# One preln layer on eight cores: row sums move into the score banks, and the vector engine's program is reordered

## The chip, the cores and the metric

The kernel runs as one program on the eight cores of one Trainium2 chip. Each core works on one sequence of the batch of eight, with its own copy of all weights, and no core talks to another. The metric is device microseconds of the slowest core. A core has five engines with queues of their own: TensorE (PE in the profile, its weight loads as PEld), VectorE (DVE), ScalarE (ACT), GpSimd (POOL) and SyncE (SP). Each runs its list of instructions in order, and they wait for one another by semaphores that count up.

## The reference, cut to what matters

```python
x = L0_attn_x                                   # [8, 2048, 4096] float32
h = (x - mean) / sqrt(var + 1e-5)               # layer norm without weights
q, k, v = h @ Wq, h @ Wk, h @ Wv                # 32 query heads, 8 key/value heads of 128
q, k = rope(q), rope(k)
attn = softmax(where(causal, q k^T / sqrt(128), -inf))
x = x + (attn v) @ Wo
h = layer norm of x
logits = h @ Wr.T                               # 4 experts, top 2, softmax over those
mid = einsum(h, A)                              # rank 16 for each expert
x = x + sum_e gates[e] * (mid[e] @ B[e].T)      # scale 4
```

## The kernel before

All matmuls are bfloat16, 128 rows by up to 512 columns, but for a few small ones in float32. Tokens are handled in four groups of 512 (called g). XT holds the normalised input transposed. PSUM has eight banks, ps0 to ps7, and a matmul's result fills one at most.

**First phase.** For 16 tiles of 128 tokens, the input is normalised (ScalarE and GpSimd), transposed on TensorE (L353) and copied to XT. Between the transposes TensorE runs the first three projections (`first_phase`, L369): the keys, the values and the queries of head 0, 32 matmuls for each group of tokens. A projection `p` goes to bank `p % 2` and is copied out by ScalarE (`evacuate`, L603). A projection of values is then transposed on TensorE (`turn_values`, L379) and copied to VV by VectorE (`values_out_of_psum`, L730). `projection` waits at its first matmul until bank `p % 2` is free, so for `p = 12` it waits for the values of projection 10, which are `v = 3`. For the last group `first_phase` issues `turn_values(3)` after position 84 of 96. A projection of keys or queries is rotated (`rotate`, three VectorE instructions, L742, L745 and L749) with a copy whose halves are swapped by two DMAs of SyncE (`swap`, L966 and L967). There are two SWP buffers, so the swap of rotation `r` waits for rotation `r - 2`. VectorE runs rotations 0 to 5, then `values_out_of_psum(3)`, then rotations 6 and 7, and only then enters the loop over slots.

**Slots.** The rest is an order written out by hand. A slot is one projection matmul of TensorE. 5760 slots (`SLOTS_QKV`) are the other 45 projections (L369), 4096 more the output projection (L443, `output_projection`), 32 for each of its 128 blocks `o`. All engines loop over the same slots. Attention goes in 1280 ticks, placed among the slots by `tick_slots`, which gives each a due slot (`DUE`) by a cost, by the time its head is ready (36 slots after the projection's last), and at least two or three slots after the tick before. A tile is one head and one group of 512 queries, and has `4 + 4g` ticks of 128 keys each. The four first ticks of a tile are on the diagonal and work on 512, 384, 256 and 128 columns. In the slot of tick `n`:

- TensorE (`attention_tick`) issues the score matmul of tick `n` (L398), the matmul with the values for tick `n - 3` (L414, called PV here), and, if tick `n - 5` was a tile's last, that tile's row sums (L425, a matmul of ones with the summed exponentials ACB).
- ScalarE takes the exponential of tick `n` (L615), and for a tile whose last tick is `n - 6` the logarithm (L622) and the exponential (L625) that give RI, the inverse of the sums.
- VectorE (`tick`) masks the diagonal block (L759) and adds the exponentials up (L765 to L780), and for a tile whose last tick is `n - 7` runs `divide` (L788), which writes AO from the PV bank and RI. In the kernel before, `divide` stands behind `tick(n)`.
- SyncE stores AO (`store_attention`, L972).

**Banks.** Banks 2 to 4 are the ring of scores (`SBANK`): a score waits for the exponential of the tick three before (`SPREV`). Banks 5 to 7 are shared by PV and row sums, in turn: PV of a tile is in bank `5 + 2 tile % 3`, its row sums in bank `5 + (2 tile + 1) % 3`. So the row sums of a tile wait for the division of the tile before (`s_norm`), and the first PV of a tile waits for the logarithm of the tile two before (`s_ln`). From tick `OFIRST` = 1216 on, where the output projection begins, the ring has banks 3 and 4 alone, as bank 2 takes the low-rank matmul of the second part.

**Second part.** For each block `o`, VectorE adds the residual at its last slot (`residual`, L795), ScalarE makes a bfloat16 copy HB and the square (`stream_copies`, L636, L647), and TensorE multiplies HB by the low-rank weights sixteen slots into the next block (`low_rank_in`, L458). After 32 blocks of a quarter, in block `o % 32 == 0`, the quarter's routing is computed: `turn_low_rank` on TensorE (L476, L479), `gates` on VectorE at slot 24 of that block (a chain of eighteen small steps, L833 to L870, each waiting for the one before), with `gate_functions` on ScalarE at slot 26 (L657, L660, L663), which waits in the middle for the eleventh of these steps. The result is transposed by `turn_gated` (L488) six slots into block `o % 32 == 2` and used by `low_rank_out` (L502). The last quarter does the same behind the last block.

## Time and profile before

| | us |
|---|---|
| median of three timed runs | 3236.97 |
| lowest and highest of them | 3005.52 and 3340.2 |
| the profiled execution, its own time | 2997.89 |
| its span on the slowest core (core 2) | 2996.3 |
| spans of all eight cores | 2982.6 to 2996.3 |
| TensorE busy on core 2 | 2856.0 |
| VectorE busy | 1563.3 |
| ScalarE busy | 1266.3 |
| GpSimd busy | 222.1 |
| mean granted clock of TensorE, eight cores | 0.982 to 0.988 |

The profile is of one execution, and its own time is the one to set a sum against. The span is from the first to the last instruction of the slowest core. Matmuls are pipelined: one of 512 columns is shown with about 380 ns, but they follow one another more closely than that, so that TensorE's busy time is not time at its peak, and a short pause does not show as idle. "Releaser" in a row is what ended a wait by its semaphore. The granted clock is the share of 2.4 GHz that TensorE was given.

### The profile page before, as it was taken

What the parts mean: (1) busy time and instruction counts of PE and PEld (TensorE: products, weight loads), DVE (VectorE), ACT (ScalarE), POOL (GpSimd) and SP (SyncE); (2) the same over time, 40 slices, a digit from 0 to 9 for tenths busy, and PEclk for the clock granted to TensorE, in tenths of its full rate; (3) what the DMA queues carried; (4) which work ended last, traced back from release to release, by engine and by line L of the source; (5) the groups of instructions that cost most, each with busy time, mean ns of one, the idle gap of its engine ahead of it and who ended that gap; (6) DMA issues with size and microseconds to landing.
All of it is one profiled execution on the core that took longest, in us unless ns stands there. A gap on an engine that the chain in (4) does not pass through costs nothing.

```text
span 2996.3 us, 54781 instructions; the slowest of 8 cores (2982.6 to 2996.3 us)
## 1 busy us (share of the span) xinstructions
PE 2856.0 (95%) x13952; PEld 1324.4 (44%) x13952; DVE 1563.3 (52%) x3138; ACT 1266.3 (42%) x2133; POOL 222.1 (7%) x278
## 2 busy tenths in 40 slices
PE   4899999999999999999999999999999999999996
PEld 2444444444444444444444444444444444444442
DVE  6746666666656656656656666643323213313313
ACT  4735555555555555555555555533311111111110
POOL 4610000000000000000000000000000000000000
PEclk7999999999999999999999999999999999999996
DMA  9633334433434434433321222354659968967954
GB/s 269 225 80 78 75 72 78 78 68 72 81 66 80 80 71 80 80 73 72 74 45 38 51 45 49 99 168 162 210 191 245 251 220 210 239 245 193 247 190 125
DMA packets 109741, 380.17 MB, mean 127 GB/s; under 512 B 16400, under 2 KB 53392, under 8 KB 81424
## 3 DMA queue, kind: packets, MB, share of 16 engines
q1 hardware_dynamic: 87664, 253.93, 28.8%
q0 software_dynamic: 19488, 118.55, 19.6%
q10 hardware_dynamic: 2304, 4.20, 0.5%
q8 instruction: 142, 2.33, 0.3%
q14 instruction: 143, 1.17, 0.1%
HBM read 390.28 MB, written 83.89 MB: 158 GB/s over the span
## 4 chain that ended last, share of the span: by engine, by line
PE 87%; DVE 4%; DMA 3%; issue 3%; ACT 2%; DVEq 0%; SPq 0%; POOL 0%; ACTq 0%; POOLq 0%
PE ps L369 40%; PE ps L443 29%; PE ps L398 7%; PE ps L414 7%; DMA XF<-x 2%; PE ps L425 1%; ACT E L615 1%; PE ps L458 1%; DVE AO L788 1%; DMA W<-wos 1%; PE ps L353 1%; PE ps L502 1%; DVE E L759 0%; DVE ACC L780 0%; DMA SWP<-QT 0%
## 5 line engine op out<-in xcount | busy, mean ns | idle before, releaser
L369 PE MATMUL ps<-XT,W 128*128 128x512 bf16 x6144 | 1544.6, 380 | 6.4 <-DVE VV L730 6.3
L615 ACT ACTIVATE E<-ps,CV 128x512 bf16<-128x512 f32 (+3 forms) x1280 | 791.5, 621 | 850.2 <-PE ps L398 526.4
L443 PE MATMUL ps<-AOT,W 128*128 128x512 bf16 x4096 | 931.7, 381 | 6.5 <-DMA W<-wos 5.4
L369 PEld LDWEIGHTS ps<-XT,W 128*128 128x128 bf16 x6144 | 594.2, 98 | 647.0 <-issue 14.8
L780 DVE TENSOR_TENSOR ACC<-ACC,E 128x512 f32<-128x512 f32 (+3 forms) x1024 | 618.4, 604 | 497.7 <-ACT E L615 428.4
L443 PEld LDWEIGHTS ps<-AOT,W 128*128 128x128 bf16 x4096 | 397.3, 98 | 488.3 <-issue 27.2
L398 PE MATMUL ps<-QT,KT 128*128 128x512 bf16 (+3 forms) x1280 | 444.5, 347 | 6.8 <-DVE QT L749 6.6
L414 PE MATMUL ps<-E,VV 128*128 128x512 bf16 (+3 forms) x1280 | 444.4, 347 | 1.9 <-ACT RI L622 1.6
L636 ACT ACTIVATE HB<-HT 128x512 bf16<-128x512 f32 x128 | 80.6, 629 | 674.2 <-DVE HT L795 674.2
L795 DVE TENSOR_TENSOR HT<-ps,HT 128x512 f32<-128x512 f32 x128 | 88.4, 691 | 352.5 <-PE ps L443 352.3
L759 DVE TENSOR_TENSOR E<-E,TRI 128x128 bf16<-128x128 bf16 x512 | 114.1, 223 | 165.6 <-ACT E L615 158.3
L398 PEld LDWEIGHTS ps<-QT,KT 128*128 128x128 bf16 x1280 | 125.3, 98 | 160.7 <-issue 11.8
L414 PEld LDWEIGHTS ps<-E,VV 128*128 128x128 bf16 x1280 | 125.2, 98 | 155.3 <-issue 6.5
L882 DVE TENSOR_TENSOR HT<-ps,HT 128x512 f32<-128x512 f32 x128 | 85.2, 685 | 124.4 <-PE ps L502 124.4
L1104 POOL DMA_DIRECT2D HT<-xt x128 | 68.7, 537 | 948.8 <-DVE HT L795 679.7
L803 DVE TENSOR_TENSOR SSQ<-SSQ,SQ 128x512 f32<-128x512 f32 x124 | 85.1, 687 | 76.4 <-ACT SQ L647 76.4
L742 DVE TENSOR_TENSOR SWP<-SWP,TAB 128x512 bf16<-128x512 bf16 x160 | 109.5, 684 | 21.7 <-DMA SWP<-QT 15.4
L1074 POOL DMA_DIRECT2D W<-w x48 | 27.1, 565 | 1073.7 <-DMA SWP<-QT 725.0
L353 PE MATMUL ps<-IDEN,XN 128*128 128x128 bf16 x512 | 46.1, 247 | 56.4 <-ACT XN L573 50.0
L1115 POOL TENSOR_SCALAR XN<-XF,AGG,RSTD 128x512 bf16<-128x512 f32 (+1 forms) x32 | 93.3, 2924 | 62.8 <-ACT RSTD L560 62.8
L603 ACT ACTIVATE QT<-ps 128x512 bf16<-128x512 f32 x128 | 75.9, 593 | 41.9 <-PE ps L369 39.2
L777 DVE TENSOR_TENSOR ACB<-ACC,E 128x512 bf16<-128x512 f32 x96 | 66.2, 689 | 52.0 <-ACT E L615 52.0
(79 smaller groups left out, 1151.8 us busy)
## 6 DMA issues: line engine op xcount, KB each, us to landing
W<-wos SPq DMA_DIRECT2D x128, 1024.0 KB, 6.7
W<-w POOLq DMA_DIRECT2D x48, 1024.0 KB, 9.4
XF<-x SPq DMA_DIRECT2D x32, 1024.0 KB, 8.7
wos<-wo POOLq DMA_DIRECT2D x64, 512.0 KB, 5.5
HT<-xt POOLq DMA_DIRECT2D x128, 256.0 KB, 7.0
out<-HT SPq DMA_DIRECT2D x112, 256.0 KB, 8.0
SWP<-QT SPq DMA_DIRECT2D x256, 64.0 KB, 2.0
aos<-AO SPq DMA_DIRECT2D x128, 128.0 KB, 1.7
```

The costliest lines, as they stand in the source:

```text
L369: ins = nc.tensor.matmul(PS[p % 2][:, 0:512], W[wb][:, c * 128:(c + 1) * 128], x_tokens(g, c), start=(c == 0), stop=(c == 31))
L398: nc.tensor.matmul(PS[SBANK[n]][:, off:512], KT[k % 2][:, i * 128:(i + 1) * 128], QT[(h % 2) * 4 + g][:, off:512], start=True, stop=True). ...
L414: nc.tensor.matmul(PS[5 + (2 * tile) % 3][:, off:512], VV[k % 2][:, i * 128:(i + 1) * 128], E[m % 6][:, off:512], start=(i == 4 * g), stop ...
L443: ins = nc.tensor.matmul(PS[p % 2][:, 0:512], W[wb][:, c * 128:(c + 1) * 128], AOT[q % 2][:, c * 512:(c + 1) * 512], start=(c == 0), stop= ...
L615: nc.scalar.activation(E[n % 6][:, off:512], PS[SBANK[n]][:, off:512], AF.Exp, bias=CV[:, 2:3], scale=SCL).then_inc(s_exp, 1)
L742: nc.vector.tensor_tensor(w, w, TAB[:, g * 1024 + 512:(g + 1) * 1024], OP.mult).then_inc(s_rc, 1)
L759: nc.vector.tensor_tensor(et[:, off:off + 128], et[:, off:off + 128], TRI[:, :], OP.mult).then_inc(s_mask, 1)
L780: nc.vector.tensor_tensor(acc[:, off:512], acc[:, off:512], et[:, off:512], OP.add).then_inc(s_add, 1)
L795: nc.vector.tensor_tensor(slot[:, :], PS[(192 + o) % 2][:, 0:512], slot[:, :], OP.add).then_inc(s_oev, 1)
L803: nc.vector.tensor_tensor(SSQ[q % 2][:, :], SSQ[q % 2][:, :], SQ[j % 2][:, :], OP.add).then_inc(s_ssq, 1)
L882: nc.vector.tensor_tensor(slot[:, :], PS[4 + k % 4][:, 0:512], slot[:, :], OP.add).then_inc(s_dadd, 1)
L1115: nc.gpsimd.tensor_scalar(XN[p][:, a:b], XF[s][:, a:b], AGG[p][:, 0:1], RSTD[p][:, 0:1], OP.subtract, OP.mult).then_inc(s_nb, 1)
```

## The change

Five things are changed, and the instructions stay the same in number and size.

1. **Row sums in the ring.** Scores and row sums are now dealt to banks 2 to 4 together, in the order in which TensorE issues them. `SBANK` and `RBANK` name the bank, `SPREV` and `RPREV` what held it before, and `ring_free` waits for that: for the exponential of a score, or for the logarithm of a tile's sums. Banks 5 to 7 hold PV alone, so that the first PV of a tile waits for the division of the tile three before, and the row sums no longer wait for a division. The first `low_rank_in` also waits for the logarithm of the last sums in bank 2.
2. **Division first.** VectorE runs `divide` ahead of `tick(n)` and its mask.
3. **Values of the first phase.** `turn_values(3)` comes after position 70 instead of 84.
4. **Rotations.** VectorE runs rotations 0 to 3, then `values_out_of_psum(3)`. The twelve instructions of rotations 4 to 7 stand in slots 0, 4, ... 44, behind that slot's ticks.
5. **Gates.** `gates` is cut in two. The first five steps stay at slot 24 of block `o % 32 == 0`; the other thirteen come at slot 2 of the next block, behind the residual of the first. ScalarE's third function moves to slot 4 of that block (`gate_exponentials`), behind its HB copy. Behind the last block the order is as before.

The diff:

```diff
--- before.py
+++ after.py
@@ -124,11 +124,25 @@
 for n in range(NTICK, NTICK + 8):
     TICKS_AT.setdefault(DUE[-1] + 4 * (n - NTICK + 1), []).append(n)
 OFIRST = min(n for n in range(NTICK) if DUE[n] >= SLOTS_QKV)
-SBANK = [2 + n % 3 if n < OFIRST else 3 + n % 2 for n in range(NTICK)]
-SPREV = [max([m for m in range(max(0, n - 4), n) if SBANK[m] == SBANK[n]], default=None)
-         for n in range(NTICK)]
+
+
+SBANK, RBANK, SPREV, RPREV = {}, {}, {}, {}
+held = {}
+for n in range(NTICK + 6):
+    if n < NTICK:
+        k = len(SBANK) + len(RBANK)
+        SBANK[n] = 2 + k % 3 if n < OFIRST else 3 + k % 2
+        SPREV[n] = held.get(SBANK[n])
+        held[SBANK[n]] = ("score", n)
+    if 0 <= n - 5 < NTICK and LAST_TICK[TICKS[n - 5][0]] == n - 5:
+        tile = TICKS[n - 5][0]
+        k = len(SBANK) + len(RBANK)
+        RBANK[tile] = 2 + k % 3 if n < OFIRST else 3 + k % 2
+        RPREV[tile] = held.get(RBANK[tile])
+        held[RBANK[tile]] = ("sums", tile)
 assert DUE[LAST_TICK[121] + 7] < SLOTS_QKV + 16
 LAST_BANK2 = max(n for n in range(NTICK) if SBANK[n] == 2)
+LAST_SUMS2 = max(t for t in range(NTILE) if RBANK[t] == 2)
 for h in range(2, 32):
     for g in range(4):
         assert DUE[LAST_TICK[TILE_OF[(h - 2, g)]]] < end_slot(pu_of(U_OF[("Q", h)], g)), (h, g)
@@ -382,8 +396,13 @@
 
         def first_phase(g, pos):
             projection(pos // 32, g, pos % 32)
-            if pos == 64 + 20:
+            if pos == (64 + 20 if g < 3 else 64 + 6):
                 turn_values(g)
+
+        def ring_free(before):
+            if before is not None:
+                kind, i = before
+                e.wait_ge(s_exp if kind == "score" else s_ln, i + 1)
 
         def attention_tick(n):
             if n < NTICK:
@@ -393,8 +412,7 @@
                 off = tick_off(n)
                 e.wait_ge(s_rope, rope_ready("Q", h, g))
                 e.wait_ge(s_rope, rope_ready("K", k, i // 4))
-                if SPREV[n] is not None:
-                    e.wait_ge(s_exp, SPREV[n] + 1)
+                ring_free(SPREV[n])
                 nc.tensor.matmul(PS[SBANK[n]][:, off:512],
                                  KT[k % 2][:, i * 128:(i + 1) * 128],
                                  QT[(h % 2) * 4 + g][:, off:512],
@@ -405,13 +423,13 @@
                 h, g = TILES[tile]
                 k = h // 4
                 off = tick_off(m)
-                if i == 4 * g and tile >= 2:
-                    e.wait_ge(s_ln, tile - 1)
+                if i == 4 * g and tile >= 3:
+                    e.wait_ge(s_norm, tile - 2)
                 e.wait_ge(s_exp, m + 1)
                 if tick_diag(m):
                     e.wait_ge(s_mask, MASKS[m + 1])
                 e.wait_ge(s_vte, 4 * k + i // 4 + 1)
-                nc.tensor.matmul(PS[5 + (2 * tile) % 3][:, off:512],
+                nc.tensor.matmul(PS[5 + tile % 3][:, off:512],
                                  VV[k % 2][:, i * 128:(i + 1) * 128],
                                  E[m % 6][:, off:512],
                                  start=(i == 4 * g), stop=(m == LAST_TICK[tile])
@@ -420,9 +438,8 @@
             if 0 <= r < NTICK and LAST_TICK[TICKS[r][0]] == r:
                 tile = TICKS[r][0]
                 e.wait_ge(s_acb, tile + 1)
-                if tile >= 1:
-                    e.wait_ge(s_norm, tile)
-                nc.tensor.matmul(PS[5 + (2 * tile + 1) % 3][:, 0:512], ONES[:, :],
+                ring_free(RPREV[tile])
+                nc.tensor.matmul(PS[RBANK[tile]][:, 0:512], ONES[:, :],
                                  ACB[tile % 2][:, :], start=True, stop=True
                                  ).then_inc(s_rs, 1)
 
@@ -451,6 +468,7 @@
             if o == 0:
                 e.wait_ge(s_awr, 16)
                 e.wait_ge(s_exp, LAST_BANK2 + 1)
+                e.wait_ge(s_ln, LAST_SUMS2 + 1)
             if j == 0 and q > 0:
                 e.wait_ge(s_mt, q)
             e.wait_ge(s_hb, o + 1)
@@ -619,7 +637,7 @@
             e.wait_ge(s_rs, tile + 1)
             if tile >= 1:
                 e.wait_ge(s_norm, tile)
-            nc.scalar.activation(RI[:, :], PS[5 + (2 * tile + 1) % 3][:, 0:512], AF.Ln
+            nc.scalar.activation(RI[:, :], PS[RBANK[tile]][:, 0:512], AF.Ln
                                  ).then_inc(s_ln, 1)
             e.wait_ge(s_ln, tile + 1)
             nc.scalar.activation(RI[:, :], RI[:, :], AF.Exp, scale=-1.0).then_inc(s_ri, 1)
@@ -659,6 +677,8 @@
             e.wait_ge(s_ga, 3 * q + 1)
             nc.scalar.activation(SM[:, 20:24], SM[:, 16:20], AF.Exp,
                                  scale=CV[:, 1:2]).then_inc(s_ga, 1)
+
+        def gate_exponentials(q):
             e.wait_ge(s_g, 17 * q + 11)
             nc.scalar.activation(SM[:, 96:112], SM[:, 80:96], AF.Exp).then_inc(s_ga, 1)
 
@@ -704,10 +724,13 @@
                 low_rank_out_of_psum(o // 32 - 1)
             if o >= 32 and o % 32 == 0 and c == 26:
                 gate_functions(o // 32 - 1)
+            if o >= 32 and o % 32 == 1 and c == 4:
+                gate_exponentials(o // 32 - 1)
             if o >= 32 and o % 32 == 2 and c == 7:
                 gated_out_of_psum(o // 32 - 1)
         low_rank_out_of_psum(3)
         gate_functions(3)
+        gate_exponentials(3)
         gated_out_of_psum(3)
         for k in range(97, 128, 2):
             store_odd(k)
@@ -785,7 +808,7 @@
             e.wait_ge(s_pv, LAST_TICK[tile] + 1)
             if tile >= 2:
                 e.wait_ge(s_aos[tile % 2], 16 * (tile // 2))
-            nc.vector.tensor_tensor(AO[tile % 2][:, :], PS[5 + (2 * tile) % 3][:, 0:512],
+            nc.vector.tensor_tensor(AO[tile % 2][:, :], PS[5 + tile % 3][:, 0:512],
                                     RI[:, :], OP.mult).then_inc(s_norm, 1)
 
         def residual(o):
@@ -803,8 +826,8 @@
             nc.vector.tensor_tensor(SSQ[q % 2][:, :], SSQ[q % 2][:, :], SQ[j % 2][:, :],
                                     OP.add).then_inc(s_ssq, 1)
 
-        def gates(q):
-            step = [17 * q]
+        def gates(q, part):
+            step = [17 * q + (5 if part else 0)]
 
             def done(ins):
                 ins.then_inc(s_g, 1)
@@ -825,6 +848,10 @@
             def over_experts(a):
                 return a.unsqueeze(2).to_broadcast([128, 4, 4])
 
+            if part == 1:
+                gates_by_router(q, done, ms, md, r4, lg, eq, l2, dl, ex, mk, m1, m2,
+                                per_tile, over_experts)
+                return
             e.wait_ge(s_t, q + 1)
             if q == 0:
                 e.wait_ge(s_sam, 1)
@@ -842,6 +869,9 @@
                                                      SM[:, t:t + 1], ms[:, t, 0:68],
                                                      OP.mult, OP.add)
             done(ins)
+
+        def gates_by_router(q, done, ms, md, r4, lg, eq, l2, dl, ex, mk, m1, m2,
+                            per_tile, over_experts):
             e.wait_ge(s_ga, 3 * q + 2)
             done(nc.vector.tensor_tensor(per_tile(lg), md[:, :, 64:68], over_experts(r4),
                                          OP.mult))
@@ -920,21 +950,20 @@
                                         OP.mult, OP.add).then_inc(s_st, 1)
         place_tokens(15)
         values_out_of_psum(2)
-        for r in range(6):
+        for r in range(4):
             for part in range(3):
                 rotate(r, part)
         values_out_of_psum(3)
-        for r in range(6, 8):
-            for part in range(3):
-                rotate(r, part)
         e.wait_ge(s_con, 32)
         for slot in range(SLOTS):
             for n in TICKS_AT.get(slot, ()):
-                if n < NTICK:
-                    tick(n)
                 m = n - 7
                 if 0 <= m < NTICK and LAST_TICK[TICKS[m][0]] == m:
                     divide(TICKS[m][0])
+                if n < NTICK:
+                    tick(n)
+            if slot < 48 and slot % 4 == 0:
+                rotate(4 + slot // 12, slot // 4 % 3)
             back = 12 + (slot - 31) // 32
             if slot % 32 == 15 and 12 <= back - 0 < 192 + 1 and back - 0 in V_OF and slot > 32:
                 values_out_of_psum(V_OF[back])
@@ -947,11 +976,14 @@
                 if c == 14 and o > 0 and (o - 1) % 32 > 0:
                     square_sum(o - 1)
                 if o >= 32 and o % 32 == 0 and c == 24:
-                    gates(o // 32 - 1)
+                    gates(o // 32 - 1, 0)
+                if o >= 32 and o % 32 == 1 and c == 2:
+                    gates(o // 32 - 1, 1)
                 if o >= 32 and 2 <= o % 32 < 18 and c in (13, 14):
                     add_delta(32 * (o // 32 - 1) + 2 * (o % 32 - 2) + c - 13)
         square_sum(127)
-        gates(3)
+        gates(3, 0)
+        gates(3, 1)
         for k in range(96, 128):
             add_delta(k)
 
```

## Rows read from the trace of the kernel before

**Rows 1.** Windows: us, busy us of PE, PEld, DVE, ACT, POOL, clock, DMA, GB/s.

```profile
175.00:1965.00 1790.00, 1747.77 (x8503) 813.67 (x8502) 1137.07 (x2363) 969.96 (x1644) 59.11 (x113) 1.00 0.35 70
```

**Rows 2.** Waits of TensorE, core 2: us in total, times, longest us.

```profile
PE ps L425 <- DVE AO L788: 27.1, 31, 1.8
PE ps L458 <- ACT HB L636: 10.1, 4, 2.9
PE ps L398 <- DVE QT L749: 6.6, 6, 1.8
PE ps L369 <- DVE VV L730: 6.3, 1, 6.3
PE ps L443 <- DMA W<-wos: 5.4, 3, 4.4
PE ps L414 <- ACT RI L622: 1.6, 3, 0.5
```

**Rows 3.** The same view, core 5.

```profile
PE ps L369 <- DVE VV L730: 9.3, 1, 9.3
```

**Rows 4.** Chain that ended last: start us, us, what.

```profile
2363.04 6.91 PE ps L443 x32
```

**Rows 5.** Timeline, 1412 to 1416 us: start, us, engine, line, instruction, idle before.

```profile
1412.44 0.59 ACT L622 ACTIVATE RI<-ps 128x512 f32<-128x512 f32 x1
1413.12 0.63 ACT L625 ACTIVATE RI<-RI 128x512 f32<-128x512 f32 x1
1413.59 0.22 PE L398 MATMUL ps<-QT,KT 128*128 128x128 bf16 x1
...
1414.21 0.23 DVE L759 TENSOR_TENSOR E<-E,TRI 128x128 bf16<-128x128 bf16 x1 [0.37 <-ACT E L615]
...
1414.95 0.68 DVE L788 TENSOR_TENSOR AO<-ps,RI 128x512 bf16<-128x512 f32 x1
...
1415.78 0.38 PE L425 MATMUL ps<-ACB,ONES 128*128 128x512 bf16 x1 [0.73 <-DVE AO L788]
```

**Rows 6.** Timeline, where a score follows the logarithm most closely, 1590 us.

```profile
1590.37 0.59 ACT L622 ACTIVATE RI<-ps 128x512 f32<-128x512 f32 x1
...
1590.66 0.22 PE L398 MATMUL ps<-QT,KT 128*128 128x128 bf16 x1
...
1591.42 0.38 PE L414 MATMUL ps<-E,VV 128*128 128x512 bf16 x1 [0.54 <-ACT RI L622]
```

**Rows 7.** Timeline, a score that waits for its rotated queries, 1598 us.

```profile
1598.42 0.68 DVE L788 TENSOR_TENSOR AO<-ps,RI 128x512 bf16<-128x512 f32 x1
...
1601.60 0.38 PE L398 MATMUL ps<-QT,KT 128*128 128x512 bf16 x1 [1.51 <-DVE QT L749]
```

**Rows 8.** Timeline, end of the first phase, rows of ACT, DVE and PE.

```profile
178.68 0.60 ACT L603 ACTIVATE VTS<-ps 128x512 bf16<-128x512 f32 x1 [6.37 <-PE ps L369]
...
183.32 0.69 DVE L742 TENSOR_TENSOR SWP<-SWP,TAB 128x512 bf16<-128x512 bf16 x1 [7.48 <-DMA SWP<-QT]
...
184.72 0.42 DVE L749 TENSOR_TENSOR QT<-QT,SWP 128x512 bf16<-128x512 bf16 x1
...
191.44 0.42 DVE L730 COPY VV<-ps 128x512 bf16<-128x512 bf16 x1
...
182.90 0.39 PE L379 MATMUL ps<-IDEN,VTS 128*128 128x128 bf16 x4
...
192.01 4.00 PE L369 MATMUL ps<-XT,W 128*128 128x512 bf16 x9 [6.35 <-DVE VV L730]
```

**Rows 9.** Timeline, routing of the first quarter, DVE and PE.

```profile
2234.15 0.18 DVE L846 TENSOR_TENSOR SM<-MD,SM 128x16 f32<-128x16 f32 x1 [0.17 <-DVE MD L841]
...
2238.10 0.68 DVE L795 TENSOR_TENSOR HT<-ps,HT 128x512 f32<-128x512 f32 x1
...
2239.70 0.38 PE L458 MATMUL ps<-HB,AWR 128*69 128x512 bf16 x1 [2.88 <-ACT HB L636]
2239.92 2.34 PE L443 MATMUL ps<-AOT,W 128*128 128x512 bf16 x7
```


## The prediction

> **What bounds the kernel now.** I read the windows first. From 175 to 1965 us, the stretch of projections with attention, TensorE is busy for 1747.8 of 1790 us at a granted clock of 1.00 [rows 1]; VectorE is busy for 1137 and ScalarE for 970. So TensorE sets the time, and the other engines matter only where TensorE waits for them. The chain of waits then gives the pace: 32 matmuls of 512 columns in 6.91 us, 0.216 us each [rows 4]. No matmul is added or taken away, so only pauses can be gained.
>
> The list of TensorE's waits names them [rows 2]: 27.1 us in 31 pauses ahead of row sums, for a division; 10.1 us for HB; 6.6 us for rotated queries; 6.3 us for the values of the first phase; 5.4 us for output weights; 1.6 us for a logarithm. A pause is understated there. A matmul is shown with 0.38 us but the next one starts 0.216 us behind it, so idle time begins to count 0.16 us late, and each pause costs 0.16 us more than it shows. Only the timelines tell which of the waits each edit reaches.
>
> **Row sums in the ring, division first.** In the ordinary case the row sums of a tile with g = 0 start at 1415.78 us, right behind the division of the tile before, which ran from 1414.95 to 1415.63; TensorE was idle for 0.73 us [rows 5]. That tile has four ticks only, so its sums come just when the division of its predecessor is due. This is what the 31 waits are: 27.1 + 31 x 0.16 = 32.1 us. In the new kernel this wait is gone. What remains is the wait for the exponential that held the bank, and with three banks dealt in turn that is the score of two ticks before. The mask of that tick starts at 1414.21 [rows 5], so its exponential was done by then, and the sums would want to go at 1415.78 - 0.90 = 1414.88. No wait is left, with over half a microsecond to spare.
>
> The edit adds waits too. The third score behind each row sum now waits for the logarithm of these sums instead of for an exponential. Queued behind that score on TensorE are its own PV matmul and every projection matmul, so a late logarithm stops everything. In the ordinary case the logarithm ends at 1412.44 + 0.59 = 1413.03 and the score started at 1413.59 [rows 5]. A release takes 0.15 us to show (division's end to sums, 1415.63 to 1415.78). That leaves 0.41 us, and the pause that is removed comes behind this score, so it doesn't eat into the margin. In the closest case, three tiles late in the stretch, the logarithm ends at 1590.96 and the score started at 1590.66 [rows 6]. There the score will wait until 1591.1, 0.45 us. But the PV matmul behind it stood at 1591.42 because it waited for the same logarithm, 0.54 us idle, and this wait goes. The three such waits cost 1.6 + 0.5 = 2.1 us and the new ones 1.35 us.
>
> The division ahead of the mask costs VectorE nothing: RI is there at 1413.12 + 0.63 = 1413.75, the mask waits for an exponential until 1414.21 [rows 5], and so 0.46 of the division's 0.68 us fall into idle time. The mask comes at most 0.2 us later, and the matmul that needs it is three ticks away. It brings something elsewhere. A score waits 1.51 us for rotated queries, and the division at 1598.42 stands right ahead of that rotation on VectorE [rows 7]. Ahead of its tick it would have filled a wait for an exponential, and the rotation ends 0.6 us earlier. I count three of the six waits at 0.6 us: 1.8 us. The other part of these 6.6 us stays, since it hangs on the order of the projections.
>
> Sum of this part: 32.1 + 2.1 - 1.35 + 1.8 = 34.7 us. Bounds: 28 us, if a fifth of the pauses comes back a tick later as a wait for masks, and 37 us if all rotation waits halve. I take 34.
>
> **Values and rotations of the first phase.** TensorE stands from 185.66 to 192.01, 6.35 us, because the copy of values (191.44) stands behind rotation 5 on VectorE, which waited for its swapped half [rows 8]. The nine matmuls behind the pause take 4.00 us instead of 9 x 0.216 + 0.16 = 2.11. That is the lower clock level: 0.42 us is the pace at 1.2 GHz, twice that at 2.4 GHz, and the engine had been idle for 6.35 us before. The pause is worth 6.35 + 0.16 + 1.89 = 8.4 us. In the new order the copy comes behind rotation 3, which ends at 184.72 + 0.42 = 185.14, so it ends at about 185.5, just when the last matmul of the phase is out. The transposes come 14 matmuls earlier, at 182.90 - 3.02 = 179.88, and their input was there at 178.68 + 0.60 = 179.28. No wait is added.
>
> Moved in its place: ten instructions of VectorE (0.4 to 0.7 us, 6 us together), four DMAs of SyncE and their waits, into 44 slots with ten ticks. SyncE has nothing else to issue there. On VectorE the masks of ticks 0 to 9 queue behind the rotations, and the swap of rotation 6 is issued later than before, as it waits for rotation 4. In the first phase one swap took long enough for VectorE to idle 7.48 us [rows 8]. Should that happen in the slots, PV matmuls wait as long as VectorE does. The cost is between 0 and 7.5 us. The long swap fell among the first phase's own loads, which are over by then, so I take 0.9, nearer to nothing. Core 5 had 9.3 us of the same wait [rows 3]. Its rotation 3 is also late, and some 2 us stay there, which makes the cores more alike rather than the slowest worse. Gain: 7.5 us, bounds 1 and 8.4.
>
> **Gates in two parts.** The residual of block 32 runs at 2238.10, behind thirteen steps of the routing that began at 2234.15, and so HB and with it `low_rank_in` come late: 2.88 us idle at 2239.70 [rows 9]. This occurs for three of the four waits for HB; the fourth is behind the last block, where the order stays. 3 x (2.88 + 0.16) = 9.1 us, less 0.3 because the middle one is shorter (the whole row has 10.1 us for four): 8.8 us. Seven matmuls behind the pause take 2.34 us instead of 1.67: 0.67 us for the clock, three times 2.0. With the second part behind the residual, its thirteen steps (3.95 us) run from about 2237.5 to 2241.5. They are needed by the transposes that stand 39 slots behind block 32's end, 8.4 us after it. So 4 us of cover remain, also with ScalarE's step in the middle behind its two copies of 1.2 us. Gain: 10.8 us, bounds 8.8 (the lower clock comes from the small float32 matmuls and stays) and 12.
>
> **The change to the output projection.** TensorE waits 4.4 us of its 5.4 for the weights of block 1 [rows 2], a load that SyncE issues behind a store of AO. An earlier division brings store and load forward by about a microsecond more than TensorE itself. I take 1.2 us, bounds 0 and 5.
>
> **Sum.** 34 + 7.5 + 10.8 + 1.2 = 53.5 us. Against the profiled execution, 2997.89 us, that gives 2944 us, a ratio of 0.982. Its span was 2996.3, so 1.6 us lie around it and stay. The three timed runs have a median of 3236.97 us and a lowest of 3005.52. My number is for an execution like the profiled one, and its own time is within 0.3% of that lowest one. The bounds added up give 38 to 62 us.
>
> A rule bears on this from outside the sum. The granted clock is 1.00 throughout the dense stretch with eight cores at work [rows 1]. The Trainium skill ("TensorE: Matmul & The Clock Gate", Part 1) says that a peak-current limiter takes a die to 13/16 of the clock once three of its cores run dense matmuls. By that rule the stretch would already run at 0.81, which this trace contradicts. A denser kernel might come nearer to it.
>
> **Rivals.**
> 1. *The pause moves.* PV matmuls wait for masks or exponentials that the pauses for division used to cover. Then a third of the 34 us stays, and the time is 2944 + 22 = 2966. For it: 31 pauses of 0.9 us are also breathing space for VectorE. Against it: VectorE is busy only 64% of the stretch [rows 1], and the mask at 1414.21 is used three ticks later. Chance 0.16.
> 2. *More than the sum.* The weights of block 1 come in time (5.4 us), the rotation waits go (another 4.8), and no lower clock remains: 2944 - 11 = 2933. For it: these waits follow VectorE's order, which is now quicker. Against it: they hang on projections and DMAs. Chance 0.16.
> 3. *The ring is too short: slower.* The place is the third score behind each of 127 row sums. If ScalarE reaches the logarithm only when another inverse (0.59 + 0.63 us) or exponential is ahead of it, each of these scores waits 1.22 - 0.41 = 0.81 us: 103 us, less 53.5, gives 3047. It decides above 0.42 us a score, that is if logarithms end 0.83 us later than in rows 5. Against it: ScalarE's order around the logarithm is not changed, and it is busy 54% of the time. Chance 0.04.
> 4. *The clock gives it back.* Fewer pauses, more current, and the mean granted clock in the dense stretches sinks. A clock 1.8% lower over the whole span costs 54 us and gives 2998; above that the change is slower. The only sign in the trace is that the clock was full throughout. Chance 0.04. The skill's page named above states the level to which it would fall.
>
> **How the numbers follow.** The forecast, 2944 with 2934 to 2960 as its own range, has a chance of 0.60. The range 2930 to 2970 takes in rivals 1 and 2 and leaves out 3, 4 and some spread between executions. A measurement of this kernel can tell about 2% from no change, and 2% faster is 2938. I put 0.09 of the forecast's chance and nearly all of rival 2's below that: 0.23 in all. Slower by over 2% (3058) needs rival 3 or 4 at their worse ends: 0.04. The rest, 0.73, is within 2%.
>
> **What would show it.** Right: the list of TensorE's waits has no row of row sums waiting for AO, none of projection waiting for VV above 3 us, and one wait for HB instead of four. The first-phase clock dip at 192 us is gone. Wrong: a new row in which scores wait for RI of L622 with many entries (rival 3), PV matmuls waiting for the masks of L759 (rival 1), or a granted clock below 0.98 on all cores (rival 4). Waits of PV in the first 15 us of the slots for rotations 6 or 7 would say that I priced these moves too low. The prediction is wrong if the pauses for division are gone and the span has not fallen by at least 38 us.

## The result and the profile after

The changed kernel takes 2954.24 us in the median of four runs (the best three 2950.83 to 2955.15), against 3003.65 and 3005.52 for the two lowest runs of the kernel before. The ratio is 0.984 with a 95% interval of 0.9822 to 0.9858. It is faster, by 1.6%, and clear of the noise. In some executions, and in all of those of the first four experiments, at least one die of the chip runs at a lower clock, whatever the kernel, so ratios go by the other executions, and those four experiments by the die that is not affected.

First the list of TensorE's waits on core 0, the slowest core of the changed kernel, as in [rows 2] (us in total, times, longest us):

```profile
PE ps L367 <- ACT XN L591: 51.8, 12, 18.6
...
PE ps L416 <- DVE QT L772: 5.5, 6, 1.5
PE ps L460 <- DMA W<-wos: 3.8, 1, 3.8
PE ps L460 <- DMA AOT<-aos: 2.8, 1, 2.8
PE ps L476 <- ACT HB L654: 1.8, 1, 1.8
...
PE ps L416 <- ACT RI L640: 0.8, 3, 0.3
```

The row of row sums waiting for AO, 27.1 us before, is gone. So is the one of the first projection waiting for VV. HB has one wait instead of four. One row is new: three scores wait for a logarithm, 0.3 us shown each. A second new row is missing on cores 0 and 6 and stands on the six others, here core 5:

```profile
PE ps L432 <- DVE E L782: 1.6, 3, 0.6
```

Two or three PV matmuls wait for a mask. All of them stand in the first ticks, before 210 us.

The timeline of the same place as [rows 5] (start, us, engine, line, instruction, idle before) shows why:

```profile
1384.36 0.59 ACT L640 ACTIVATE RI<-ps 128x512 f32<-128x512 f32 x1
...
1385.04 0.63 ACT L643 ACTIVATE RI<-RI 128x512 f32<-128x512 f32 x1
...
1385.51 0.22 PE L416 MATMUL ps<-QT,KT 128*128 128x128 bf16 x1
...
1385.91 0.69 DVE L811 TENSOR_TENSOR AO<-ps,RI 128x512 bf16<-128x512 f32 x1 [0.15 <-issue]
...
1386.52 0.22 DVE L782 TENSOR_TENSOR E<-E,TRI 128x128 bf16<-128x128 bf16 x1
...
1386.81 0.38 PE L442 MATMUL ps<-ACB,ONES 128*128 128x512 bf16 x1
```

The score of 128 columns and the row sums behind it are 1.30 us apart; before they were 2.19 apart (1413.59 and 1415.78). The difference is the 0.89 us of the pause. The division starts 0.24 us behind the end of RI and runs ahead of the mask. The margin of the new wait is there too: the logarithm ends at 1384.95, 0.56 us before the score.

The end of the first phase, as in [rows 8]:

```profile
178.15 0.60 ACT L621 ACTIVATE VTS<-ps 128x512 bf16<-128x512 f32 x1 [6.37 <-PE ps L383]
179.34 0.39 PE L393 MATMUL ps<-IDEN,VTS 128*128 128x128 bf16 x4
179.57 7.50 PE L383 MATMUL ps<-XT,W 128*128 128x512 bf16 x34
...
183.32 0.41 DVE L753 COPY VV<-ps 128x512 bf16<-128x512 bf16 x1
```

Thirty-four matmuls run through the end of the phase in 7.50 us, 0.216 us apart, with no pause and at a granted clock of 1.00. The transposes come 0.59 us behind the end of the copy that feeds them.

The routing of the first quarter, as in [rows 9]:

```profile
2192.02 0.69 DVE L818 TENSOR_TENSOR HT<-ps,HT 128x512 f32<-128x512 f32 x1 [0.24 <-DVE MD L868]
2192.63 0.17 DVE L876 TENSOR_TENSOR SM<-MD,SM 128x16 f32<-128x16 f32 x1
2192.86 0.63 ACT L654 ACTIVATE HB<-HT 128x512 bf16<-128x512 f32 x1 [1.31 <-DVE HT L818]
...
2194.47 0.38 PE L476 MATMUL ps<-HB,AWR 128*69 128x512 bf16 x1
...
2196.02 0.63 DVE L900 TENSOR_TENSOR GM<-MD,SM 128x64 bf16<-128x64 f32 x4
...
2199.53 0.41 PE L506 MATMUL ps<-IDEN,GM 128*64 128x128 bf16 x8
```

The residual (L818) now stands ahead of the second part (from L876 on), HB is there a microsecond before its matmul at 2194.47, and the second part ends at 2196.65, 2.9 us before the transposes need it.

**Where the time went, stage by stage.** The matmuls and their order are nearly the same in both kernels, so the start of the n-th matmul of one can be compared with that of the other. The table gives how much earlier a stage's last matmul starts, beyond what the stage before had gained. It is worked out from the traces, as a mean over the cores whose matmuls were all recorded (six in each profile here, three in the first four experiments). "To 178" is the first phase, "to 210" its end and the first ticks, "to 1945" the projections with attention, "to 1978" the start of the output projection, "to 2735" the three routings; times are those of the kernel before.

| kernel | to 178 | to 210 | to 1945 | to 1978 | to 2735 | to the last matmul | total |
|---|---|---|---|---|---|---|---|
| changed kernel, first profile | -0.2 | 8.6 | 29.7 | 1.3 | 12.0 | -0.4 | 51.0 |
| changed kernel, second | -0.2 | 9.0 | 29.7 | 2.2 | 11.8 | -0.3 | 52.3 |
| changed kernel, third | 0.8 | 8.6 | 29.7 | 1.6 | 12.0 | -0.4 | 52.3 |
| kernel before, second profile | 0.6 | 0.4 | 0.0 | 0.9 | 0.3 | -0.7 | 1.4 |

The stage with attention repeats to 0.1 us, the others to a microsecond. TensorE gains 51 to 52 us. But the slowest core's span fell by 44.5 us only, from 2996.3 to 2951.8, and this has its place behind the last matmul. The spans of two of the changed kernel's cores:

```profile
core 0: 2951.8 us, clock 0.982
...
core 2: 2931.8 us, clock 0.988
```

On core 0 the last matmul ends at 2926.9 and the core at 2951.8: a tail of 24.9 us. Core 1 has 25.2, core 2 11.0. SyncE's issues at the end of core 0:

```profile
2925.77 22.05 SPq L1036 DMA_DIRECT2D out<-HT  x10
```

Ten stores of 256 KB are issued over 22 us. From issue to landing such a store takes 5.4 us in the median on core 0 in its last 27 us, and 3.2 us on core 2 in its last 17 us (out<-in, engine, count, size, median us to landing; first core 0, then core 2):

```profile
out<-HT SPq DMA_DIRECT2D x10, 256.0 KB, 5.4
```

```profile
out<-HT SPq DMA_DIRECT2D x9, 256.0 KB, 3.2
```

Core 0's DMA engines moved 194 GB/s from 2925 to 2935 us and 189 in the ten us behind, those of core 2 326 GB/s from 2915 to 2925 us.

### The profile page after: what moved, and what is told of

Same layout as the page of the kernel before. It is cut to its first block, busy times and chain, and to the rows that moved or that the text cites. A ratio compares the mean times of both kernels' runs of the same rounds, so it can differ in the third digit from the quotient of the medians.

```text
span 2951.8 us, 54782 instructions; the slowest of 8 cores (2931.8 to 2951.8 us)
## 1 busy us (share of the span) xinstructions
PE 2847.2 (96%) x13952; PEld 1326.4 (45%) x13952; DVE 1566.3 (53%) x3138; ACT 1266.3 (43%) x2133; POOL 222.3 (8%) x278
## 4 chain that ended last, share of the span: by engine, by line
PE 93%; DMA 2%; DVE 2%; issue 1%; ACT 1%; POOL 0%; SPq 0%; DVEq 0%; ACTq 0%; POOLq 0%
PE ps L383 43%; PE ps L460 30%; PE ps L416 8%; PE ps L432 8%; DMA XF<-x 1%; PE ps L442 1%; PE ps L476 1%; PE ps L367 1%; PE ps L520 1%; DVE BST L940 0%; DVE HT L912 0%; DMA W<-wos 0%; PE ps L393 0%; ACT XN L591 0%; DMA aos<-AO 0%
## 5 line engine op out<-in xcount | busy, mean ns | idle before, releaser
L818 DVE TENSOR_TENSOR HT<-ps,HT 128x512 f32<-128x512 f32 x128 | 88.4, 691 | 340.8 <-PE ps L460 339.8
L416 PEld LDWEIGHTS ps<-QT,KT 128*128 128x128 bf16 x1280 | 125.2, 98 | 162.4 <-issue 14.5
L811 DVE TENSOR_TENSOR AO<-ps,RI 128x512 bf16<-128x512 f32 x128 | 88.3, 690 | 46.8 <-ACT RI L643 40.5
L1106 POOL DMA_DIRECT2D W<-w x48 | 27.1, 565 | 1045.3 <-DMA SWP<-QT 703.5
L367 PE MATMUL ps<-IDEN,XN 128*128 128x128 bf16 x512 | 46.6, 248 | 53.5 <-ACT XN L591 51.8
```

Of the source, the lines that this page charges most:

```text
L416: nc.tensor.matmul(PS[SBANK[n]][:, off:512], KT[k % 2][:, i * 128:(i + 1) * 128], QT[(h % 2) * 4 + g][:, off:512], start=True, stop=True). ...
L811: nc.vector.tensor_tensor(AO[tile % 2][:, :], PS[5 + tile % 3][:, 0:512], RI[:, :], OP.mult).then_inc(s_norm, 1)
L818: nc.vector.tensor_tensor(slot[:, :], PS[(192 + o) % 2][:, 0:512], slot[:, :], OP.add).then_inc(s_oev, 1)
```

## The experiments

The first four kernels each have one part of the change on the kernel before. They are read by the traces of cores 0 to 3, and their times are not used. Three of these cores (1 to 3) had all their matmuls recorded.

**The ring alone.**

```diff
 # kernel before, with SBANK, RBANK, SPREV, RPREV and ring_free of the change
-                if tile >= 1:
-                    e.wait_ge(s_norm, tile)
+                ring_free(RPREV[tile])
 # and the loop of VectorE as before: tick(n), then divide
```

> The kernel before with the row sums in the ring alone; the division stays behind its tick. Theory A (the ring takes the 31 waits away): the list of TensorE's waits has no row sums waiting for AO, scores waiting for the logarithm are three short ones, and the time falls by 32.1 + 2.1 - 1.35 = 33 us, ratio 0.989. Theory B (both edits are needed): a wait for the ring or the masks remains and the gain is under 20 us, ratio above 0.993. Theory C (the ring is too short): scores wait for L622 in most of 127 places and the kernel is slower.

**The division first alone.**

```diff
-                if n < NTICK:
-                    tick(n)
                 m = n - 7
                 if 0 <= m < NTICK and LAST_TICK[TICKS[m][0]] == m:
                     divide(TICKS[m][0])
+                if n < NTICK:
+                    tick(n)
```

> The kernel before with the division ahead of its tick alone; row sums stay in banks 5 to 7. Theory A (the ring is what takes the 31 waits away; the division moves by too little): at least half of the 27.1 us of waits for AO remain, gain under 18 us. Theory B (the wait was VectorE's order, not the bank): the inverse is there at 1413.75, so the division could end at 1414.5 and the row sums go at 1414.65, before the 1414.88 at which TensorE would come. Then nearly all 31 waits go with this edit alone: gain 30 to 34 us, ratio 0.989, and the ring brings nothing on top but the 2 us of PV waits.

**Values and rotations alone.**

```diff
-            if pos == 64 + 20:
+            if pos == (64 + 20 if g < 3 else 64 + 6):
...
-        for r in range(6):
+        for r in range(4):
...
-        for r in range(6, 8):
-            for part in range(3):
-                rotate(r, part)
...
+            if slot < 48 and slot % 4 == 0:
+                rotate(4 + slot // 12, slot // 4 % 3)
```

> The kernel before with values and rotations of the first phase alone (edits 3 and 4). Theory A: the pause of 6.35 us and the lower clock behind it go, at a cost of about 0.9 us of waits for masks in the first ticks: gain 7.5 us, ratio 0.9975. Theory B: waits for masks or swaps in the first ticks give back over half: gain under 4 us, with PV of L414 waiting for L759 for over 3 us between 185 and 210 us.

**Gates in two parts alone.**

```diff
-                    gates(o // 32 - 1)
+                    gates(o // 32 - 1, 0)
+                if o >= 32 and o % 32 == 1 and c == 2:
+                    gates(o // 32 - 1, 1)
... # and in ScalarE's program
+            if o >= 32 and o % 32 == 1 and c == 4:
+                gate_exponentials(o // 32 - 1)
```

> The kernel before with the gates in two parts alone (edit 5). Theory A: three of the four waits for HB go (8.8 us) and with them the lower clock behind them (2 us): gain 10.8 us, ratio 0.9964. Theory B: the clock behind them is lower because of the small float32 matmuls ahead, and stays: gain 8.8 us, with the granted clock between 2236 and 2243 us as low as before. Theory C: the transposes of block 34 now wait for the second part: a wait of L488 for GM at block 34, gain under 5 us.

What TensorE gained, in the stages of the table above:

| kernel | to 178 | to 210 | to 1945 | to 1978 | to 2735 | to the last matmul | total |
|---|---|---|---|---|---|---|---|
| ring alone | -1.5 | 1.9 | 28.8 | 0.5 | -0.1 | -0.3 | 29.3 |
| division first alone | -0.2 | -0.1 | 25.9 | 2.8 | 0.5 | -0.2 | 28.7 |
| values and rotations alone | 0.8 | 8.7 | 0.0 | 0.6 | -0.7 | -0.9 | 8.5 |
| gates alone | 0.6 | 1.1 | -0.1 | 1.9 | 11.7 | -0.9 | 14.5 |

The parts keep to their stages: rotations give 8.7 us to 210 and nothing after, gates 11.7 us at the three routings. The stage to 1978 lies between 0.5 and 2.8 us in kernels that don't touch it, so differences there say little. The table sets three cores against six of the kernel before, whose cores differ by up to 3 us in the stages to 210 and to 2735. Set against the same three cores, the rotations gain 7.4 us to 210 and the gates 12.4 at the routings, and the stage to 1945 stays as it is.

For rotations and gates theory A holds. With the rotations alone the wait for VV is gone, and PV matmuls wait for masks for 1.2, 1.0 and 1.6 us on cores 0, 1 and 3 and not at all on core 2. With the gates alone one wait for HB is left, the transposes have no new wait, and the granted clock is 1.00 at all three routings (2205 to 2245, 2445 to 2485, 2690 to 2720 us).

The surprise is in the first two lines. The ring alone takes all waits for AO away and gains 28.8 us to 1945, as theory A said, if a little less. But the division first, alone, gains 25.9 us there, with the old banks. Together they gain 29.7. These are not two terms of a sum: both edits aim at the same pauses. The ring removes them by no longer asking for the division, the other edit removes most of them by having it done in time. Theory B of the second run has the cause right and is somewhat too high: it said nearly all waits and 30 to 34 us. What the division first leaves, on core 0:

```profile
PE ps L425 <- DVE AO L788: 3.1, 6, 1.0
```

Six waits are left, and seven (3.2 us) on each of cores 1 to 3, of 31. The common case, core 1:

```profile
1395.42 0.63 ACT L625 ACTIVATE RI<-RI 128x512 f32<-128x512 f32 x1
...
1396.29 0.69 DVE L788 TENSOR_TENSOR AO<-ps,RI 128x512 bf16<-128x512 f32 x1 [0.15 <-issue]
1396.90 0.21 DVE L759 TENSOR_TENSOR E<-E,TRI 128x128 bf16<-128x128 bf16 x1
...
1397.19 0.38 PE L425 MATMUL ps<-ACB,ONES 128*128 128x512 bf16 x1
```

The division starts 0.24 us behind RI instead of 1.20 (1413.75 to 1414.95 in [rows 5]). It ends at 1396.98, and the row sums go 0.21 us later, with no idle time before them: the division is in time, but only just.

**The changed kernel and the kernel before again.** The first was run twice more, the second once, for their tails.

> The changed kernel again, as the one to hold the next three against, and for a second sample of its ends. If the end of the last stores is the chip's spread and not the change's, the tail behind the last matmul is 11 to 25 us here too, but on other cores than 0 and 1; if the change makes it, cores 0 and 1 again have 25 us and the others 10 to 17.

> The changed kernel once more, on the same chip as the two beside it: TensorE's end at 2925 to 2927 in the mean, tail 12 to 16, ratio 0.982 to 0.984.

> The kernel before once more, for a second sample of its tail behind the last matmul: the first profile had 12.6 us in the mean of eight cores (10.9 to 15.1), three of the changed kernel 15.7, 12.7 and 18.3. Theory A (the change lengthens the tail by bringing the cores' ends together): 11 to 13.5 again. Theory B (the tail varies from execution to execution by what two cores do to each other's stores): it can be anything from 12 to 19, and a value above 15 would show it.

The changed kernel took 2953.39 us in the second series of runs (ratio 0.982, interval 0.979 to 0.985) and 2955.01 in the third (0.9837, 0.9816 to 0.9858). The tails behind the last matmul, worked out from the traces:

| kernel | last matmul ends, mean of 8 cores | tail, mean | tail, least to most |
|---|---|---|---|
| before | 2976.6 | 12.6 | 10.9 to 15.1 |
| before, second profile | 2976.8 | 15.5 | 11.0 to 18.5 |
| changed | 2925.3 | 15.7 | 10.5 to 25.2 |
| changed, second | 2926.3 | 12.7 | 9.8 to 16.2 |
| changed, third | 2924.7 | 18.3 | 11.5 to 22.5 |

The long tails sit on cores 0 and 1 in the first profile, nowhere in the second, on six cores in the third. The kernel before has a longer one too, in its second profile: 15.5 us in the mean, above the 15 that was to show that the tail varies by itself. The third profile of the changed kernel missed its expectation of 12 to 16 us, with 18.3. So the tail varies from execution to execution of one kernel. That the change lengthens it is not shown: 12.6 and 15.5 before against 15.7, 12.7 and 18.3 are too few to tell. Cores 0 and 1, 2 and 3, 4 and 5, 6 and 7 have tails alike, within 4.1 us in these five profiles (24.9 and 25.2 beside 11.0 and 11.5 in the changed kernel's first).

**Half the last stores left out.** Every second block of the last 512 tokens isn't written in this kernel.

```diff
-        for k in range(97, 128, 2):
-            store_odd(k)
...
-            e.wait_ge(s_os[i], 16 * 32)
+            e.wait_ge(s_os[i], 16 * (24 if i % 2 else 32))
```

> The changed kernel without the sixteen stores of the last quarter that ScalarE issues (every second block of the last 512 tokens is not written). It measures the tail behind the last matmul. Theory A (the tail is store bandwidth at the chip's memory, shared between cores): the tail is 5 to 9 us on all cores with under 3 us between them, and the slowest core gains 6 us or more. Theory B (the tail is the latency of the last stores): it stays at 10 to 11 us at the least.

TensorE ends at 2925.3 us in the mean, as with all stores, and the tails are 3.7 to 5.5 us, 4.7 in the mean. The time was 2940.06 us, 13 us below the changed kernel beside it. The sixteen stores that are left land faster, too: 2.3 us in the median on core 0, where they took 5.5. So the tail is no fixed latency of the last store. It hangs on how many stores are under way together, and more than half of it belongs to sixteen of them. Theory A's direction holds, with tails even shorter than it said. Whether the cores' shared memory or each core's own DMA engines set the rate was not tried.

**Output weights early.**

```diff
                     if TILES[tile] == (31, 0):
+                        load_wo(1)
                         load_attention(0, 28, 32, s_aob)
...
-                if c == 0 and o < 32:
+                if c == 0 and 0 < o < 32:
```

> The changed kernel, but SyncE issues the output weights of block 1 ahead of its wait for the last stores of AO, not behind it. In the changed kernel that load is issued at 1925.8 on core 0, 7 us behind the last projection, and TensorE waits 3.8 us for it and runs eight matmuls at the lower clock. Theory A (the place in SyncE's queue is the cause): the wait goes, the first output weights are issued within 1 us of the last projection, gain 4 to 6 us a core. Theory B (the DMA engines are the limit): the load of AOT, now behind a megabyte, comes later by what is gained, and the sum of both waits stays at 5 to 7 us.

SyncE's issues on core 0:

```profile
1918.66 0.32 SPq L1028 DMA_DIRECT2D W<-wos  x1
1921.71 0.32 SPq L1013 DMA_DIRECT2D AOT<-aos  x1
```

The load goes out at 1918.66, where the changed kernel issued it at 1925.77, and TensorE's wait for it is gone from core 0. The wait for AOT stays: 3.1 us on core 0, 1.3 on core 3. The stage to 1978 gains 5.4 us against 1.3 to 2.2, so 3 to 4 us. The mechanism is theory A's and the size a little under it. In the time none of it arrived: 2954.9 us. The profiled execution's tails were 14.5 to 27.4 us, 19.4 in the mean, which is where its gain went.

**Ticks due 42 slots behind their queries.**

```diff
-            ready = [end_slot(pu_of(U_OF[("Q", h)], g)) + 36,
+            ready = [end_slot(pu_of(U_OF[("Q", h)], g)) + 42,
...
-            at = max([int(want)] + [r for r in ready if r > 36])
+            at = max([int(want)] + [r for r in ready if r > 43])
```

> The changed kernel with the ticks of a head due 42 slots behind its projection of queries instead of 36 (1.3 us later). Theory A (the seven remaining waits of scores for rotated queries, 0.4 to 1.7 us, are there because the ticks come too early): 5 of about 7 us go, and with the ticks less crowded also the waits for L640. Theory B (late ticks are packed closer and wait for ScalarE instead): the rows of scores waiting for QT shrink, and PV or score waits for L633 or L640 take their place, gain within 1 us of nothing.

No wait of a score for QT is left on any core. The waits for the logarithm grow from 0.8 us in three to 1.4 us in five. The stage to 1945 gains 36.7 us against 29.7: 7.0 us, and the time is 2945.06 us, ratio 0.979 (0.975 to 0.983). Theory A, and more than the 5 us it said: the six waits show 5.5 us, and with 0.16 us more for each they cost 6.5, by the distances of the matmuls' starts.

**Both moves.**

> The changed kernel with both moves that paid off in TensorE's own time: the output weights of block 1 issued early and ticks due 42 slots behind their queries. In single runs they brought the end of TensorE forward by 5.1 and 6.4 us, while the first was eaten by a longer tail of stores (19.4 us mean against 12.7 and 15.7). If the two are independent, TensorE ends at 2926 - 11 = 2915 us in the mean of the cores. Theory A (the tail's length is chance): a tail of 13 to 16, time 2938 to 2942, ratio 0.978. Theory B (the sooner the cores are done together, the longer the tail): tail above 19, time as without the early weights, 2945.

The stages add up: 36.6 us to 1945 and 6.3 to 1978, 63.2 in total, the last matmul ends at 2914.2 in the mean, and the tail is 14.7 us. The time is 2940.61 us, ratio 0.9795 (0.9774 to 0.9817), with the changed kernel on the same chip at 2955.01. The intervals just touch (0.9816 and 0.9817), but the slowest of its four runs, 2945.11 us, is below the fastest of the changed kernel beside it, 2947.99, and TensorE's own gain is eleven microseconds. This version beats both kernels. Theory A of the tail fits here, but one profile can't prove it.

**Without the ring.** The changed kernel with banks and waits of the kernel before.

> The changed kernel with the banks of the kernel before: division first, rotations and gates stay, but row sums go to banks 5 to 7 and wait for the division of the tile before. With the division first alone, on the kernel before, 6 of 31 waits were left (3.1 us) and the gain from 210 to 1958 us was 27 us against 31 for the ring alone. Expected: TensorE ends 4 to 5 us later than in the changed kernel, at 2930 us in the mean; ratio 0.985. If the ring matters more once the other waits are gone, it is over 8 us later.

| kernel | to 178 | to 210 | to 1945 | to 1978 | to 2735 | to the last matmul | total |
|---|---|---|---|---|---|---|---|
| without the ring | 1.4 | 8.9 | 25.8 | 2.3 | 11.9 | -0.5 | 49.7 |
| output weights early | -0.3 | 9.2 | 29.7 | 5.4 | 11.8 | 0.0 | 56.0 |
| ticks due at 42 | -1.3 | 8.6 | 36.7 | 1.2 | 11.9 | -0.7 | 56.4 |
| both moves | -0.2 | 8.9 | 36.6 | 6.3 | 11.9 | -0.3 | 63.2 |

It loses 3.9 us to 1945, and its last matmul ends at 2928.7 us in the mean, 4.0 behind the changed kernel on the same chip, as expected. Its time, 2953.99 us, ratio 0.9844, can't be told from the changed kernel's. The ring, the largest edit in the code, is worth 4 us of 52 once the division is first, and the division first is worth 0.9 us (29.7 against 28.8) once the ring is there.

## Why the prediction was right or wrong

The time, 2954.24 us, lies in the range of 2930 to 2970, 10 us above the forecast of 2944, and the ratio is 0.984 for a forecast of 0.982. What failed is the step from the sum to the chances. I said that a measurement of this kernel can tell about 2% from no change, and so gave 0.73 to "within 2%" and only 0.23 to "faster", although my whole case was for 54 us less. The runs that are compared agree within 0.4% for each kernel on one chip, and the interval of the ratio is 0.2% to either side: a gain of 1.6% is plain. With rows that agreed on the sign in every term, the chance should have stood on faster. The mistake was to take a round 2% for the noise. In the sum, the term that failed is one that I had put at nothing without a reason: it kept all that lies behind the last matmul as it was. From the slowest core before to the slowest after, that grew from 15.1 to 24.9 us, which is the size of the 10 us. The other terms together are 1 to 2.5 us above the 51 to 52 us that TensorE gained in the mean, some too high and some too low.

**What bounds the kernel: right.** TensorE alone, through its pauses. Every stage gained about what its pauses had cost.

**Row sums and division: size nearly right, cause wrongly divided.** I took 34 us. The stage to 1945 gave 29.7, and the part behind it, where the last two of these pauses lie, 1.3 to 2.2 together with the output projection's start: 31 to 32 in all. The pauses themselves were sized right, with the 0.16 us that a pause costs beyond what it shows. Two smaller terms were too large. The waits of PV for the logarithm, 2.1 us, did not go: [rows 6]'s PV matmul was to be free once its own wait was dropped, and it came late again, behind the score that took over the wait (core 0):

```profile
1560.15 0.22 PE L416 MATMUL ps<-QT,KT 128*128 128x128 bf16 x1 [0.28 <-ACT RI L640]
...
1560.59 0.38 PE L432 MATMUL ps<-E,VV 128*128 128x512 bf16 x1 [0.23 <-issue]
```

A matmul of 128 columns is followed 0.056 us later in the ordinary case, here 0.44 us later. The rotation waits fell by 1.1 us (6.6 to 5.5), not 1.8. And I put the whole 32.1 us under the ring and almost nothing under the division, which I had costed as filling idle time. My own numbers held the contrary. RI was there at 1413.75 and the sums wanted 1414.88, so a division of 0.68 us put first would have been in time. The run with the division first alone shows that it is, at 24 of the 31 places. I didn't ask what each edit would do without the other.

**New waits of the ring: right.** Three of about 0.44 us, no others; the margin of 0.41 us that I gave the common case held everywhere else.

**Values and rotations: mechanism right, size near by luck.** 7.5 us said, 8.6 to 9.0 measured. Two errors cancel there. I allowed 0.9 us for the moved rotations, and they cost about 2: the stage to 210 takes 23.3 to 23.4 us on cores 0 and 6, which have no wait for a mask, and 25.3 to 25.7 on cores 1, 3, 5 and 7, which have two or three. That is the sign I had named for a price that is too low. Against it, I had priced the pause by core 2, where the stage took 31.9 us before, and over the six cores it took 33.4. I also counted ten moved instructions of VectorE where there are twelve. My 2 us that were to stay on core 5 for the late rotation 3 did not show.

**Gates: mechanism right, clock wrongly counted.** 10.8 us said, 11.7 to 12.0 measured. The residual's turn was as said: by the distances of the starts the three pauses cost 3.05, 2.71 and 3.05 us, 8.8 together. The lower clock I had put at 0.67 us for each of three places, by the seven matmuls that one row showed. The starts behind them give 1.7 us for a place, but at two places on cores 0, 1, 2 and 7 and at one on cores 3 to 6. This is gone too: the granted clock is 1.00 on all cores from 2180 to 2210, 2415 to 2445 and 2655 to 2690 us. The pause made it and not the small float32 matmuls, since they are all still there.

**Start of the output projection: too high.** 1.2 us said. The stage's gain of 1.3 to 2.2 us is about what the two last pauses for row sums, 0.9 and 1.4 us before, account for, and kernels that don't touch the stage differ by as much. Both waits are still there.

**What lies around TensorE: not fixed.** I made the sum against core 2 and kept everything behind the last matmul. It is 10 to 27 us and varies from core to core and from execution to execution. The forecast of TensorE's own end, 53.5 us earlier, was off by 1 to 2.5 us. The other 7 to 9 us between 51 to 52 and the 43.7 us from the profiled execution before (2997.89) to the median after (2954.24) lie behind the last matmul, where the slowest core is the one with the worst mix of both.

**The rivals.** The ring being too short and the clock giving it back did not occur: three scores wait for a logarithm and not over a hundred, and the granted clock of the cores is 0.982 to 0.988 in the first profiles of both kernels. The limit of 13/16 that the Trainium skill names ("TensorE: Matmul & The Clock Gate", Part 1) for a die with three cores on dense matmuls did not show in the executions compared here, with eight cores at work. The moved pause did not occur either: its 22 us would be missing in the stage to 1945, which repeats to 0.1 us.

## What to carry to other kernels

Where two edits aim at one wait, work out each without the other: the cheap reordering on the producer's side may do nearly all of what the restructured buffers do. A pause of the bounding engine is best priced by the distance of its starts, and each stage by the start of its last instruction, which repeats to 0.1 us in the long stage here and to about a microsecond in the others, where the time of the slowest core wanders by ten. And judge a small forecast gain against the spread of runs that can be compared, not against a customary threshold. A term read from one core, even the slowest, is that core's: its pause before the first ticks was the shortest of the six cores.

## What the runs showed of the hardware

- Sixteen stores of 256 KB more or less move the end by some 11 us: tails of 3.7 to 5.5 us without them, 9.8 to 27.4 us with them. A store of that size takes 3.2 us to land on one core and 5.4 us on another in one execution, at 326 and 194 GB/s, and 2.3 us with half the stores. Cores 0 and 1, 2 and 3, and so on have tails alike. Why was not tried.
- Like pauses of TensorE at the three routings of the kernel before, 2.6 to 2.9 us for HB, were followed by a stretch at the lower of its two clock levels at some places and not at others. On core 2 it was the first and third (mean granted clock 0.94 from 2220 to 2250 us and 0.92 from 2710 to 2732) and not the second (1.00 from 2470 to 2490), on cores 3 to 6 the second alone (0.91 from 2470 to 2490, 1.00 in the other two). In the changed kernel, with the pause gone, the clock stays at 1.00 on all cores.
- A matmul that waits for VectorE or ScalarE starts 0.15 us behind the end it waited for: row sums 1415.63 to 1415.78, projection 191.86 to 192.01, score 1560.00 to 1560.15. The PV matmul that waited for a logarithm ended at 1590.96 started at 1591.42, 0.46 us behind. It has three more semaphores to wait for, but that these make the difference was not tried.
